# Attention values grouped in pairs, the softmax sums behind them, and another order of the shared PSUM banks

### What is the reference?

```python
x = x + gnn(layernorm(x), adj, ...)
sx = einsum('bsh,ndh->bnsd', layernorm(x), hl_w) + hl_b     # 4 heads of 32 features
q, k, v = ...                                               # q has 4 experts per head
scores = einsum('bnesd,bntd->bnest', q, k) * d ** 0.5 + causal
att = softmax(scores, axis=-1)
qkv = einsum('bnest,bntd->bnesd', att, v)
...                                # gate over the experts, layernorm, ffn, layernorm, gate over heads
```

### Which lines change?

The values of chunk 0 move from slot 6 to slot 11, where those of chunk 1 already are. The sums L, which stood in slot 7 of a step, move to slot 0, where they follow the values of chunks 2 and 3 of the same head. The other shared uses get other slots and banks, and two VectorE steps of the graph layer move by one slot with them. No computation is added or left out.

```diff
-AV_SLOT = [6, 11, 16, 16]
+AV_SLOT = [11, 11, 16, 16]
...
 USES = [
-    ("mT", 0, 0, 1), ("q", 0, 1, 0), ("nat0", 0, 1, 1), ("nat1", 0, 3, 1), ("xnT", 0, 7, 0), ("L", 0, 7, 1),
-    ("LT", 0, 9, 0), ("hu0", 0, 10, 1), ("hu1", 0, 15, 0),
-    ("mT", 1, 0, 1), ("q", 1, 2, 0), ("msg0", 1, 2, 1), ("msg1", 1, 2, 0), ("nat0", 1, 5, 1), ("nat1", 1, 6, 1),
-    ("L", 1, 7, 0), ("fxT", 1, 9, 1), ("LT", 1, 9, 0), ("fxT_b", 1, 9, 0), ("h1T", 1, 14, 1), ("h1T_b", 1, 15, 0),
-    ("xn2T", 2, 0, 0), ("h2", 2, 1, 1), ("sxT", 2, 3, 0), ("h2_b", 2, 3, 1), ("mT", 2, 4, 1), ("q", 2, 6, 0),
-    ("L", 2, 7, 1), ("nat0", 2, 8, 0), ("LT", 2, 8, 1), ("kT", 2, 10, 0), ("nat1", 2, 11, 1),
-    ("mT", 3, 1, 0), ("nat0", 3, 3, 1), ("q", 3, 4, 0), ("foT", 3, 7, 1), ("L", 3, 7, 0), ("foT_b", 3, 8, 1), ("v", 3, 9, 0), ("nat1", 3, 9, 1), ("sxn", 3, 11, 1), ("fg", 3, 13, 0),
-    ("LT", 3, 14, 0), ("fg_b", 3, 15, 1),
+    ("L", 0, 0, 0), ("mT", 0, 0, 1), ("q", 0, 2, 0), ("nat0", 0, 3, 1), ("LT", 0, 4, 0), ("nat1", 0, 5, 1), ("xnT", 0, 7, 0),
+    ("hu0", 0, 10, 1), ("hu1", 0, 13, 0),
+    ("L", 1, 0, 1), ("mT", 1, 0, 0), ("msg0", 1, 2, 1), ("q", 1, 3, 0), ("msg1", 1, 4, 1), ("LT", 1, 5, 0), ("nat0", 1, 6, 1),
+    ("nat1", 1, 7, 0), ("fxT", 1, 9, 1), ("fxT_b", 1, 9, 0), ("h1T", 1, 14, 1), ("h1T_b", 1, 15, 0),
+    ("L", 2, 0, 1), ("xn2T", 2, 0, 0), ("h2", 2, 1, 1), ("sxT", 2, 3, 0), ("h2_b", 2, 3, 1), ("mT", 2, 4, 1), ("q", 2, 6, 0),
+    ("LT", 2, 7, 1), ("nat0", 2, 8, 0), ("kT", 2, 10, 0), ("nat1", 2, 11, 1),
+    ("L", 3, 0, 0), ("mT", 3, 1, 1), ("LT", 3, 2, 0), ("nat0", 3, 3, 1), ("q", 3, 4, 0), ("nat1", 3, 7, 0), ("foT", 3, 7, 1),
+    ("foT_b", 3, 8, 1), ("v", 3, 9, 0), ("sxn", 3, 11, 1), ("fg", 3, 13, 0), ("fg_b", 3, 15, 1),
 ]
...
-    "stats": (0, 0), "xn": (0, 3), "upd0": (0, 12), "upd1": (0, 15), "agg0": (1, 2), "agg1": (1, 4), "x2": (1, 5),
-    "stats2": (1, 5), "xn2": (1, 11), "nz": (3, 10), "gate": (2, 12), "gate2": (3, 1), "y": (0, 6), "xc": (0, 6),
+    "stats": (0, 0), "xn": (0, 3), "upd0": (0, 12), "upd1": (0, 14), "agg0": (1, 2), "agg1": (1, 5), "x2": (1, 6),
+    "stats2": (1, 6), "xn2": (1, 11), "nz": (3, 10), "gate": (2, 12), "gate2": (3, 1), "y": (0, 6), "xc": (0, 6),
```

### Where does the old version spend its time?

The page is one execution under the profiler, slowest core; times in us unless marked ns, Lnnn a source line. Parts: engine busy times, 40 slices in busy tenths (PEclk is TensorE's granted clock), DMA queues, the critical chain, the costliest instruction groups (busy, mean ns, idle before and its releaser), DMA issues.

```text
span 1253.1 us, 30462 instructions
## 1 busy us (share of the span) xinstructions
PE 1115.6 (89%) x9492; PEld 644.7 (51%) x9584; DVE 970.0 (77%) x2173; ACT 636.3 (51%) x1330; POOL 594.5 (47%) x475
## 2 busy tenths in 40 slices
PE   4789899999999999999999999999999999998823
PEld 2446464555656455555655455565545555554412
DVE  3577767787878888887888878787888888777476
ACT  1245554645555555545555564555556555554411
POOL 2012352636464564547455463646456454747321
PEclk8789999999999999999999999999999999999956
DMA  3342333333413333241423323241333322130000
GB/s 108 96 125 73 107 81 95 83 104 80 119 49 97 93 82 95 79 115 46 131 66 87 102 67 107 77 120 50 96 93 83 95 80 74 53 101 7 19 17 17
DMA packets 81894, 102.37 MB, mean 82 GB/s; under 512 B 11700, under 2 KB 61364, under 8 KB 81844
## 3 DMA queue, kind: packets, MB, share of 16 engines
q1 hardware_dynamic: 81844, 101.72, 29.1%
HBM read 63.41 MB, written 23.07 MB: 69 GB/s over the span
## 4 chain that ended last, share of the span: by engine, by line
PE 63%; DVE 20%; issue 8%; ACT 2%; DVEq 1%; POOL 1%; POOLq 0%; ACTq 0%
PE O L708 10%; PE MX L678 9%; PE ST L693 8%; PE SH L744 6%; PE SH L715 4%; PE SH L789 4%; PE MX L682 3%; PE SH L761 3%; PE SH L756 3%; PE SH L736 3%; DVE mx L1027 2%; PE ST L696 2%; DVE xn L1045 2%; PE SH L778 2%; DVE zr L1145 2%
## 5 line engine op out<-in xcount | busy, mean ns | idle before, releaser
L1027 DVE TENSOR_REDUCE mx<-MX 128x1 f32<-128x384 f32 (+3 forms) x704 | 430.9, 637 | 113.5 <-PE MX L682 99.1
L886 ACT ACTIVATE PT<-ST 128x512 f32<-128x512 f32 (+1 forms) x704 | 361.3, 558 | 135.5 <-PE ST L696 131.9
L558 POOL TENSOR_TENSOR psum<-PT 128x768 f32<-128x768 f32 x128 | 229.8, 1816 | 178.6 <-ACT PT L886 172.3
L678 PE MATMUL MX<-KT,QT 96*128 96x512 f16 (+3 forms) x1024 | 255.8, 303 | 19.8 <-DVE mx L1027 15.9
L693 PE MATMUL ST<-QT,KT 98*128 98x512 f16 (+1 forms) x704 | 236.4, 364 | 4.3 <-ACT PT L886 2.0
L708 PE MATMUL O<-PT,V 128*32 128x512 f32 (+3 forms) x2048 | 181.8, 444 | 16.4 <-ACT PT L886 16.0
L678 PEld LDWEIGHTS MX<-KT,QT 96*128 96x128 f16 x1024 | 91.6, 98 | 158.8 <-issue 65.1
L682 PE MATMUL MX<-maskneg,identb 128*128 128x128 bf16 (+2 forms) x676 | 162.1, 240 | 0.0
L618 POOL TENSOR_TENSOR trs<-tve,mhalf 128x16 f32<-128x16 f32 x30 | 87.3, 2912 | 146.2 <-DVE tve L1183 144.9
L696 PE MATMUL ST<-masknegT,identb 128*128 128x128 bf16 (+1 forms) x640 | 147.8, 231 | 0.0
L618 POOL TENSOR_TENSOR rs<-ve,mhalf 128x4 f32<-128x4 f32 x32 | 32.6, 1018 | 195.3 <-DVE ve L1040 195.3
(11 more groups left out here) (179 smaller groups left out, 1701.0 us busy)
## 6 DMA issues: line engine op xcount, KB each, us to landing
QT<-q_scratch SPq DMA_DIRECT2D x128, 256.0 KB, 3.8
adj_i<-adj SPq DMA_DIRECT2D x16, 1024.0 KB, 6.4
q_scratch<-qhi SPq DMA_DIRECT2D x64, 128.0 KB
q_scratch<-qlo SPq DMA_DIRECT2D x64, 128.0 KB
mrep<-nonzero_scratch SPq DMA_DIRECT2D x64, 128.0 KB
xin<-x SPq DMA_DIRECT2D x16, 256.0 KB, 3.0
x2ring<-x SPq DMA_DIRECT2D x16, 256.0 KB, 2.5
KT<-khi SPq DMA_DIRECT2D x128, 32.0 KB, 3.1
```

What stands on the lines that cost most here:

```text
L558: pool.tensor_tensor(psum[:, e0:e0 + ne], first, second, ALU.add).then_inc(added, 1)
L678: nc.tensor.matmul(MX[:, mx_bank(n, pos), i * w:i * w + w], QT[0:96, n, e0 + i, P * c:P * c + P], KT[0:96, n, 0:w], start=(i == 0), stop=F ...
L886: nc.scalar.activation(PT[:, n % 2, a:a + ne * w], ST[:, (11 * n + c) % 2, 0:ne * w], ACT.Exp, scale=SCALE).then_inc(exp_done, 1)
L1027: nc.vector.tensor_reduce(mx[:, n % 2, e0:e0 + ne, c], tile, AX.X, ALU.max).then_inc(mx_free, 1)
```

### What were the times without the change?

| | |
|---|---|
| time, median of 3 runs | 1256.2 us (1253.69 to 1256.59) |
| profiled execution | 1255.02 us, span 1253.1 us |
| PE (TensorE) busy | 1115.6 us, 89% |
| DVE (VectorE) busy | 970.0 us, 77% |
| ACT (ScalarE) busy | 636.3 us, 51% |
| POOL (GpSimd) busy | 594.5 us, 47% |
| granted TensorE clock, mean | 0.962 |

### What was expected?

The prediction took TensorE to bound the kernel: 1256 us less 18 us for fewer strip boundaries, with shifts in waits cancelling, gave 1238, rounded to 1239 us. Range 1227 to 1254 us; faster 0.78, within 0.3% 0.12, slower 0.10.

### What happened to the run time?

The edit cost 4.2% of the run time.

The changed kernel takes 1309.6 us in the median of 6 runs (1301.5 to 1310.9), the kernel before 1255.1 us: a ratio of 1.042, 95% interval 1.039 to 1.045. It is slower by 54 us. The profiled execution took 1301.54 us and is the fastest of the six, so what it shows is if anything too small.

The account below looks back on a forecast made before the run.

Parts of the forecast that it names:

- TensorE bounds the kernel: Whole span: TensorE is busy 90% or more of nearly every slice, so its own time saved should leave the total.
- The boundary term: TensorE leaving 32-column strips after values and sums: twice per head instead of four times, 0.14 us each, 18 us saved.
- The term for waits: A few us saved at the first masked outputs (L744) cancel a few us of new waits for the maxima.
- longer stretches without scores will starve VectorE: Values and sums grouped together leave VectorE short of scores, bringing back a few us of waits for the maxima.
- The old wait for the low part of the maxima: Masked outputs (L744) wait 12.1 us for it; moving from slot 1 to 3 in the first head saves a few us.
- The way to the other side: Side work crowded into first slots on two banks waits 0.4 us more per head, 26 us, giving 1264 us; slower 0.10.
- GpSimd's addition: Needed by the sums right after the last values; ends at 606.79, those values start at 608.30, so in time.

### Why was the prediction wrong?

**Main cause.** The change takes TensorE's values and sums out of a stretch in which VectorE is behind, where they cost little, and puts them where VectorE waits for TensorE. The number that shows it: leaving the sums out saves 27.2 us where they stood before the change and 52.6 us where they stand after it, although they are 79.9 us of TensorE's busy time in the kernel before. That place alone accounts for about 25 us of the 54. VectorE's waits for the maxima and their high part show the other side: 99.1 us before, 155.5 us with the change, 112.2 us with the change and the sums left out. The values' share is shown by moving them alone: 14 us slower (1269.9 us) with 6.5 us less of TensorE's busy time; putting them back in the changed kernel gained 9 us (1300.5 us). In step 2 the time from the transposed maxima to the masked outputs was 5.88 to 5.89 us in the kernel before, in the changed one, with the values alone moved, and with the sums left out of the kernel before, so 2.65 us of TensorE's work in it had been free.

**The step that failed** is the first one: "TensorE bounds the kernel", so that what the change takes out of its own time should come out of the total; the 18 us were put down as "all on the path". It was read from a busy share of 90% and more. Busy TensorE time is not the same as time that the kernel waits for TensorE. TensorE and VectorE each run a fixed order and hand each other banks; in slots 4 to 8 of step 2 VectorE's chain is the longer one, and TensorE's work there had slack behind it. The page before held a hint that the prediction left out, 20% of the chain of work that ended last on VectorE:

```profile
PE 63%; DVE 20%; issue 8%; ACT 2%; DVEq 1%; POOL 1%; POOLq 0%; ACTq 0%
```

**The boundary term was right.** The 18 us were two boundaries per head fewer, at which TensorE leaves the 32-column strips. Two boundaries of about 0.14 us fell away per head, and TensorE's busy time fell by 20.9 us where 18 were forecast. It was paid for by 67.0 us more of TensorE's idle time.

**The term for waits was wrong in size.** It let a few us saved for the masked outputs cancel a few us of new waits for maxima, and the sum, 1238 us, was put down as 1239. The prediction did name what the sums in slot 0 bring, "longer stretches without scores will starve VectorE", but at a few us: VectorE's waits for the maxima rose from 99.1 to 127.7 us, and 27.8 us for their high part came with them. The old wait for the low part of the maxima did go (12.1 us at the masked outputs), but the masked outputs as a whole went from 14.8 to 50.0 us and the waits for maxima from 15.9 to 20.3. The way to the other side (1264 us) had the right kind of event, side work waiting for reads of shared banks, at 0.4 us more per head; TensorE's idle time grew by about 1.0 us per head (67.0 us over 64 heads). But it blamed the crowding of the first slots and the banks, and that is not the main cause: with both groupings and the old slots and banks of the other uses the kernel took 1329.3 us, and with the sums' work left out but their use of the bank in slot 0 kept, the changed kernel fell to 1257.0 us. Moving the waiting uses later gave 1331.9 us, with the waits turned into waits for maxima, and the transposed maxima ahead of the sums gave 1317.4 us.

**GpSimd's addition** was in time, as forecast: in the step looked at it ended 2.1 us before the sums that read it.

**What stays open.** With the sums left out of both, the changed kernel is still 29 us slower (1257.0 against 1227.9). The values moved alone explain 14, or 9 by what putting them back gained. How the rest divides between the other uses' new places and the lower clock told below, worth up to about 20 us of the whole change by an estimate, was not separated. Two runs that would help were not made: the sums moved alone with all else as before, and the new places of the other uses alone. The account also forecast every run too fast, by 3 us (the kernel before without its sums) to 37 us (the waiting uses moved later) beyond its ranges, so it holds for the direction, and its sizes stay open.

### What carries over to other kernels?

When two engines hand banks to each other in fixed orders, ask of each block of work what the engine would do in its place: if it would wait, the block is free there and can cost nearly its full length elsewhere (52.6 us of time for 57.8 us of busy time here). A busy share does not answer that (TensorE was busy for 950 of the 1000 us between 100 and 1100 us of the kernel before); leaving the block out and timing the kernel does. Before grouping work on one engine to save its switching time, look at which engine is behind in the stretch that loses the work, and how long its partner is left without input in the stretch that gains it.

### What did the runs show of the hardware?

TensorE's clock fell in the middle of the changed kernel. Stretches of it (bounds, length, busy us with instruction counts of TensorE, its weight loads, VectorE, ScalarE and GpSimd, granted clock, DMA share, GB/s):

```profile
659.00:663.00 4.00, 1.22 (x9) 0.77 (x8) 3.72 (x8) 2.06 (x5) 1.56 (x1) 0.92 0.01 2
663.00:670.00 7.00, 7.00 (x29) 2.82 (x30) 2.33 (x5) 1.86 (x4) 4.92 (x3) 0.56 0.12 37
670.00:677.00 7.00, 6.54 (x76) 3.62 (x77) 5.36 (x12) 3.46 (x8) 2.56 (x2) 1.00 0.37 89
```

After the two waits of 1.44 and 1.33 us, in which TensorE was busy for 1.22 of 4 us, it ran most of the next 7 us at the lower of its two levels, 1.2 instead of 2.4 GHz: the granted clock is 0.56. Between 100 and 1100 us the kernel before has a mean of 1.00. So new waits cost more than their own length: the masked outputs at 662.82 took 1.32 us instead of 0.76. Over the whole span the mean of the profiled executions is 0.956 instead of 0.962; (1 - 0.956) x 1299.2 - (1 - 0.962) x 1253.1 = 9.5 us, an estimate of the most that this adds there. But that execution was the fastest of six, with the highest clock. The next took 1304.2 us at 0.955, and the four of 1309.4 to 1310.9 us had 0.948 to 0.950; by the same sum, with 0.948 and a span of 1307.5 us, the clock adds up to about 20 us of the 54.

In the kernel with both groupings and the old order (0.938, span 1327.4 us) the sum gives up to 35 us of the 74 lost. It does not explain why the sums cost more in slot 0: leaving them out lowered the clock in both kernels (to 0.951 to 0.955 before, to 0.938 to 0.943 after), and by the same estimate that took about 10 us from either saving.
